# Row maxima of the next pass ahead of a step's values, and query and output turns within the passes

## The diff under test

Three things move in the list of stages for two key tiles; nothing is computed differently. In passes 0 and 1 `maxima` stands directly behind `probs`, ahead of `values` (and `norm`), as it does in pass 2 already. The `qturn` stages of the next pass move from the boundary into the last step of a pass, two of them ahead of `norm j 0`; `norm j 1` moves behind the maxima of the next pass's second step, `query 1` and `qstack` move to earlier places, and `project 0`, `settle 0` and `norm 2 0` stand later. GpSimd adds the projection's bias to the second batch's rows (`x1_bias(1)`) behind `qstack 3` instead of behind `keys 1 1`.

```diff
-probs 0 0 1, values 0 0 0, maxima 1 1, kturn 1 0, qturn2 1 0,
-probs 0 1 0, turn x1T 1, values 0 0 1, maxima 1 2, keys 1 1, qturn2 1 1,
-probs 0 1 1, values 0 1 0, maxima 1 3, qturn2 1 2, kturn 1 1, query 1, qstack 2, norm 0 0, values 0 1 1,
-qturn2 1 3, qturn 2 0, qturn 2 1, qturn 2 2, qturn 2 3,
-probs 1 0 0, maxima 2 0, norm 0 1,
-probs 1 0 1, values 1 0 0, maxima 2 1, qturn2 2 0,
-probs 1 1 0, values 1 0 1, maxima 2 2, qturn2 2 1,
-probs 1 1 1, values 1 1 0, maxima 2 3, qturn2 2 2, qstack 3, norm 1 0, values 1 1 1, qturn2 2 3,
-qturn 3 0, qturn 3 1, qturn 3 2, qturn 3 3,
-probs 2 0 0, maxima 3 0, norm 1 1,
-probs 2 0 1, maxima 3 1, values 2 0 0, qturn2 3 0, turn oxT 0,
+probs 0 0 1, maxima 1 1, values 0 0 0, kturn 1 0, qturn2 1 0,
+probs 0 1 0, turn x1T 1, maxima 1 2, keys 1 1, values 0 0 1, qturn2 1 1, query 1, qstack 2,
+probs 0 1 1, maxima 1 3, values 0 1 0, qturn2 1 2, kturn 1 1, norm 0 0, qturn 2 0, qturn 2 1, values 0 1 1,
+qturn 2 2, qturn 2 3, qturn2 1 3, qstack 3,
+probs 1 0 0, maxima 2 0,
+probs 1 0 1, maxima 2 1, norm 0 1, values 1 0 0, qturn2 2 0,
+probs 1 1 0, maxima 2 2, values 1 0 1, qturn2 2 1,
+probs 1 1 1, maxima 2 3, values 1 1 0, qturn2 2 2, qturn 3 0, qturn 3 1, norm 1 0, values 1 1 1,
+qturn 3 2, qturn 3 3, qturn2 2 3,
+probs 2 0 0, maxima 3 0,
+probs 2 0 1, maxima 3 1, norm 1 1, values 2 0 0, qturn2 3 0, turn oxT 0,
 probs 2 1 0, maxima 3 2, values 2 0 1, qturn2 3 1,
-probs 2 1 1, maxima 3 3, values 2 1 0, project 0, qturn2 3 2, settle 0, norm 2 0, values 2 1 1,
-qturn2 3 3,
-probs 3 0 0, norm 2 1,
-probs 3 0 1, values 3 0 0, turn x2T 0,
+probs 2 1 1, maxima 3 3, values 2 1 0, qturn2 3 2, project 0, qturn2 3 3,
+probs 3 0 0, settle 0, norm 2 0, values 2 1 1,
+probs 3 0 1, norm 2 1, values 3 0 0, turn x2T 0,
...
-                        if K == 2 and at[1] == K - 1:
-                            x1_bias(at[0])
-                            if at[0] == 0:
-                                for u in range(FREE_UNITS):
-                                    split_unit(u)
+                        if K == 2 and tuple(at) == (0, K - 1):
+                            x1_bias(0)
+                            for u in range(FREE_UNITS):
+                                split_unit(u)
                     elif stage == "qstack":
                         query_stack(*at)
+                        if K == 2 and at[0] == 2 * B - 1:
+                            x1_bias(1)
```

## What the kernel has to compute

```python
qh = _heads(q, Wq, bq)
kh = _heads(k, Wk, bk)
vh = _heads(v, Wv, bv)
attn_raw = jnp.einsum('bhqd,bhkd->bhqk', qh, kh) * SCALE
attn = jnp.where(attn_mask, -jnp.inf, attn_raw)
attn = jax.nn.softmax(attn, axis=-1)
x = jnp.einsum('bhqk,bhkd->bhqd', attn, vh)
x = x.transpose(0, 2, 1, 3).reshape(q.shape[0], q.shape[1], D)
return x @ Wp + bp
```

## The kernel as it stood

| | |
|---|---|
| median of 3 runs | 347.43 us (347.34 to 352.95) |
| the profiled execution's own time | 344.84 us |
| its span | 343.1 us |
| mean granted TensorE clock | 0.922 of full speed |
| TensorE (PE) busy | 295.6 us, 86% |
| VectorE (DVE) busy | 241.1 us, 70% |
| ScalarE (ACT) busy | 152.1 us, 44% |
| GpSimd (POOL) busy | 85.9 us, 25% |
| chain that ended last | PE 64%, DVE 19%, ACT 7% |

### Profiler output for the unedited kernel

How to read it: one execution, slowest core, us unless ns; L and a number is a source line. 1 busy time by engine, 2 the same in 40 slices (tenths; PEclk the granted TensorE clock), 3 DMA queues, 4 the chain that set the end, 5 groups by cost and what they waited for, 6 DMA issues and landing times.

```text
span 343.1 us, 5468 instructions
## 1 busy us (share of the span) xinstructions
PE 295.6 (86%) x1909; PEld 240.0 (70%) x1909; DVE 241.1 (70%) x606; ACT 152.1 (44%) x281; POOL 85.9 (25%) x114
## 2 busy tenths in 40 slices
PE   5496996989799888898698979979999999999790
PEld 5385896868556544555357959868889899999680
DVE  6775569689958467668265994977766766567946
ACT  1538461230865564762674324324444444444320
POOL 3602140591505760300000000135434343000000
PEclk9989898765989989879899989999999999999996
DMA  7724210032000040200000000021111100000101
GB/s 228 222 73 93 63 41 21 3 92 62 2 0 2 0 124 0 61 3 1 2 0 0 2 0 3 0 61 58 37 50 46 32 0 1 3 0 2 61 5 65
DMA packets 18867, 13.02 MB, mean 38 GB/s; under 512 B 3856, under 2 KB 18704, under 8 KB 18704
## 3 DMA queue, kind: packets, MB, share of 16 engines
q1 hardware_dynamic: 18832, 12.60, 12.5%
HBM read 11.54 MB, written 1.05 MB: 37 GB/s over the span
## 4 chain that ended last, share of the span: by engine, by line
PE 64%; DVE 19%; ACT 7%; issue 3%; DMA 3%; SPq 2%; POOL 1%; ACTq 0%; DVEq 0%
PE bank L1313 26%; PE bank L1580 19%; DVE mx L1137 5%; PE bank L1520 4%; ACT pr L853 3%; PE bank L1421 3%; PE bank L1477 3%; PE bank L1495 2%; PE bank L1330 2%; DMA raw<-in_L_attn_Wqkv 2%; PE bank L1530 1%; DVE xr L967 1%; DVE st L939 1%; DVE qt L1217 1%; DVE xr L1229 1%
## 5 line engine op out<-in xcount | busy, mean ns | idle before, releaser
L873 ACT ACTIVATE xtf<-bank 128x512 f32<-128x512 f32 x48 | 28.7, 598 | 81.4 <-PE bank L1313 81.4
L1212 DVE TENSOR_TENSOR mterm<-xtf 128x512 f32<-128x512 f32 x48 | 35.4, 738 | 35.8 <-ACT xtf L873 35.6
L1137 DVE TENSOR_REDUCE mx<-bank 128x2 f32<-128x512 f32 x64 | 39.9, 685 | 16.4 <-PE bank L1477 16.4
L1580 PE MATMUL bank<-weH,qt 128*128 128x256 f32 x192 | 38.8, 285 | 3.9 <-DVE qt L1217 3.6
L1580 PEld LDWEIGHTS bank<-weH,qt 128*128 128x128 f32 x192 | 31.4, 190 | 6.8 <-DVE qt L1217 5.3
L1217 DVE TENSOR_TENSOR qt<-mterm,qt 128x512 fp32r<-128x512 f32 x48 | 34.2, 712 | 1.6
L649 POOL CAST weH<-raw 128x512 fp32r<-128x512 f32 x12 | 9.3, 772 | 99.0 <-PE bank L1580 99.0
L881 ACT ACTIVATE qt<-xtf 128x512 fp32r<-128x512 f32 x48 | 30.4, 633 | 1.5
L1229 DVE SCALAR_TENSOR_TENSOR xr<-bank,comb,xr 128x256 f32<-128x256 f32 x64 | 26.7, 476 | 1.9 <-PE bank L1580 1.9
L1580 PE MATMUL bank<-weL,qt 128*128 128x256 f32 x96 | 27.1, 282 | 0.0
L1313 PE MATMUL bank<-xtH,weH 128*128 128x512 f32 x48 | 19.3, 403 | 0.0
(11 more groups left out here) (229 smaller groups left out, 733.4 us busy)
## 6 DMA issues: line engine op xcount, KB each, us to landing
raw<-in_L_ffn_w SPq DMA_DIRECT2D x48, 128.0 KB, 2.2
xr<-in_x SPq DMA_DIRECT2D x8, 128.0 KB, 3.8
share<-in_mask_Bx1xSxS_bk SPq DMA_DIRECT2D x1, 1024.0 KB, 7.3
out<-xr SPq DMA_DIRECT2D x4, 256.0 KB, 2.5
raw<-in_L_attn_Wqkv SPq DMA_DIRECT2D x3, 256.0 KB, 6.7
cx<-in_ctx SPq DMA_DIRECT2D x2, 256.0 KB, 2.9
raw<-in_L_xattn_Wk SPq DMA_DIRECT2D x2, 128.0 KB, 3.9
raw<-in_L_xattn_Wv SPq DMA_DIRECT2D x2, 128.0 KB, 4.8
```

What stands on the lines that cost most here:

```text
L873: act.activation(HID[:, n % 2, :], bank("h", n)[:, :], ACT.Relu).then_inc(s["act_emptied"], 1)
L1137: dve.tensor_reduce(m["mx"][:, i, first:first + 3:2, 0], bank("smax", j, i, n)[:, :].rearrange("p (h k) -> p h k", h=2), AX.X, ALU.max).th ...
L1212: chain(dve.tensor_tensor(HLOW[:, n % 2, :], HID[:, n % 2, :], HID[:, n % 2, :], ALU.mult))
L1580: ins = pe.matmul(y, {"H": HHI, "L": HLO}[x_][:, n % 2, i * P:(i + 1) * P], expert_weights(y_, u)[:, D:2 * D], start=(k == 0 and p == 0 an ...
```

## Expected

In attention passes 0 to 2 a loop through six banks, no full engine, sets the pace. Steps give 1.5 to 3 us, boundaries 2.5 to 3.5: 4 to 6.5 of 347.43 us, so 342.5 us, range 337.5 to 346.5.

## Timing with the edit

New time over old: 1.0235, so slower.

| | before | after |
|---|---|---|
| median | 347.51 us (4 runs) | 356.36 us (354.15 to 360.18, 4 runs) |
| profiled execution | 344.84 us, span 343.1 | 354.21 us, span 352.4 |
| mean granted TensorE clock, same execution | 0.922 | 0.899 |

The ratio is 1.0235, with a 95% interval of 1.012 to 1.035: slower, though not surely by over 2%.

The account below looks back on a forecast made before the run.

Parts of the forecast that it names:

- the one on the output turns: Boundaries of attention passes: two turns moved behind maxima lose about 1 us of wait each; norm 0 of pass 1 gains none.
- The maxima ahead of the values: Attention passes 0 and 1: taking values out of the bank loop saves 0.25 to 0.5 us in each of six steps, 1.5 to 3 us.
- The loop through the ring of banks: Attention passes 0 to 2: no engine is full; a loop through six banks sets the pace, 3.90 us a step.
- The 1.3 us for the stacking on GpSimd: Pass boundaries: TensorE's 1.3 us wait for stacking goes, as the bias no longer precedes it.
- The rival named for slower: Evacuations and waiting maxima hold back values and output turns; each of 12 steps grows 0.3 us, to 351 us; slower: chance 0.05.

## Afterwards

### Why the prediction was wrong

The forecast was 342.5 us, 4 to 6.5 us less than before; it took 356.36 us, by the ratio 2.35% more than before.

**The main cause** is that the moved stages open waits of TensorE, the longest ahead of the output turns (stage `norm j g`: ScalarE copies the summed values out of their bank, TensorE turns the copy), and that TensorE then runs its matmuls at half clock. With `values j 1 1` issued ahead of three of those turns, into the waits, and all else of the change kept, the kernel took 348.65 us, a ratio of 1.0037 (0.998 to 1.0094) to the kernel before, against 1.0235 for the change as made.

The loss is in part the waits themselves and in part the clock. The attention, from the first scores to the first routing matmul, took 91.30 us instead of 84.75 in the profiled executions. With small matmuls of no use issued into four of the waits, TensorE was at half clock there for 17.1 us, as in the kernel before, and the attention took 88.00: 3.25 of the 6.55 us stayed, in one profiled execution of each. A straight-line fit of the time against the mean clock, over 53 runs of eight kernels, says much the same: at equal clock the changed kernel stands 4.2 us above the kernel before (351.6 against 347.4, estimates with a standard error of about 1.1), and its mean clock of 0.890 instead of 0.920 makes the other 4.0 us, at 1.3 us for each 0.01. But the split is rough: with the maxima alone moved, small matmuls in the waits raised the mean clock from 0.886 to 0.920 and took 7.5 us off, which is 2.2 us for each 0.01. Issuing the values ahead takes the first part away (347.1 at equal clock) and some of the second (clock 0.908).

**Where the wait comes from.** The step that failed is the one on the output turns. The prediction counted about 2 us less wait there: the second turn of a pass, `norm j 1`, was to lose about 1 us in two passes as it moves behind maxima, and the first turn, `norm j 0`, was to gain nothing in pass 1. That the first turns could wait longer, it put at nothing in its sum. All these waits together, 6.7 us, were to shrink and grew to 9.0. An output turn needs ScalarE's copy of the summed values, and ScalarE takes its work in the order of the list. Before, TensorE came to `norm 0 0` at 112.34 without any wait, the copy having started at 110.10:

```profile
110.10 0.62 ACT L864 ACTIVATE tmp<-bank 128x512 f32<-128x512 f32 x1
```

```profile
112.34 0.60 PE L1530 MATMUL bank<-ident,tmp 128*128 128x128 f32 x4
...
134.51 0.66 PE L1530 MATMUL bank<-ident,tmp 128*128 128x128 f32 x4 [1.18 <-ACT tmp L864]
...
160.52 0.66 PE L1530 MATMUL bank<-ident,tmp 128*128 128x128 f32 x4 [1.18 <-ACT tmp L864]
```

What covered it were the 24 matmuls of `query 1`, about 3.1 us from 109.39 on. The change moves them a step earlier. TensorE is then at the turn while ScalarE still copies a query tile and two key tiles out of their banks; ScalarE's timeline and TensorE's, after:

```profile
113.92 0.60 ACT L839 ACTIVATE lin<-bank 128x512 fp32r<-128x512 f32 x1 [1.07 <-PE bank L1421]
114.42 1.08 ACT L824 ACTIVATE kt<-bank 128x512 fp32r<-128x512 f32 x2
115.37 0.62 ACT L864 ACTIVATE tmp<-bank 128x512 f32<-128x512 f32 x1
```

```profile
116.04 0.66 PE L1530 MATMUL bank<-ident,tmp 128*128 128x128 f32 x4 [1.48 <-ACT tmp L864]
116.45 0.87 PE L1421 MATMUL bank<-identr,mq 128*128 128x128 f32 x8
117.25 1.94 PE L1520 MATMUL bank<-share,vx 128*32 128x512 f32 x8
...
140.22 0.66 PE L1530 MATMUL bank<-ident,tmp 128*128 128x128 f32 x4 [1.48 <-ACT tmp L864]
...
169.97 0.66 PE L1530 MATMUL bank<-ident,tmp 128*128 128x128 f32 x4 [2.41 <-ACT tmp L864]
```

In passes 0, 1 and 2 the first output turn now waits 1.48, 1.48 and 2.41 us; it was 0, 1.18 and 1.18. In pass 1 it is two more copies of query tiles set ahead of the copy of the sums, in pass 2 the exponentials of `probs 3 0 0`. The `values j 1 1` that follow these turns in the list write another bank and wait for no copy, which is why issuing them ahead works. The second output turns did shrink in passes 0 and 1, from 0.97 each to 0.68 and 0.52, together by 0.7 us where about 2 were counted.

**The clock, which the prediction left out.** Its sum has no term for TensorE's granted clock. The changed kernel by stretches (the column before the last two is the granted clock):

```profile
114.50:117.40 2.90, 1.42 (x17) 1.29 (x20) 0.63 (x2) 1.86 (x5) 0.00 (x0) 0.97 0.00 0
117.40:120.60 3.20, 3.20 (x20) 1.53 (x16) 0.05 (x1) 1.40 (x4) 0.00 (x0) 0.50 0.00 0
120.60:124.40 3.80, 2.78 (x18) 1.74 (x17) 1.85 (x4) 3.00 (x7) 3.34 (x4) 0.95 0.00 0
124.40:130.50 6.10, 5.42 (x27) 3.05 (x27) 5.93 (x12) 2.63 (x5) 5.91 (x8) 0.50 0.15 43
130.50:141.40 10.90, 9.42 (x70) 5.57 (x69) 6.19 (x15) 7.18 (x14) 3.12 (x3) 0.97 0.24 74
141.40:154.40 13.00, 11.79 (x61) 7.54 (x54) 6.42 (x15) 6.23 (x12) 3.71 (x4) 0.50 0.14 40
```

The clock falls to its lower level, 1.2 GHz, near 117 after the wait of 1.48, near 124 after several short waits, and near 141 after the second 1.48, where it stays for 13 us. Eight `values` matmuls that last 1.07 us at the full 2.4 GHz last 1.94 there. The time at half clock between the first scores and the first routing matmul, from the granted clock in pieces of half a microsecond, is 30.7 us after and 17.1 before. Filling the waits with small matmuls, the order unchanged, brought it back to 17.1 us in the profiled run and that stretch from 91.30 to 88.00 us. The Trainium skill, "TensorE: Matmul & The Clock Gate", section "A second HAM failure mode: psum-queue depth-cycling", describes a kernel whose matmul groups cycle through PSUM banks with short idles between them, so that the clock swings between its two levels. The trace agrees: waits of 1.5 us and less stand before all three falls.

**The maxima ahead of the values.** The prediction took 1.5 to 3 us from them, six steps at 0.25 to 0.5. With the maxima moved alone and small matmuls in three waits the kernel took 347.6 us on the mean, where the kernel before with the same matmuls took 345.9: no gain. The step was sized by the wrong pair of rows: 3.90 us from maxima to maxima, while from scores to scores the kernel before already did a plain step in 3.64 (125.73 to 129.37); after it is 3.63. The loop through the ring of banks only moves its wait from the scores into the maxima.

**What was right.** The 1.3 us for the stacking on GpSimd went, though the scores then wait 1.4 us more for ScalarE's copies of the turned queries. VectorE's and ScalarE's work stayed the same. The rival named for slower had evacuations ahead of the output copies holding the turns back; that happened, but not as every step growing by 0.3 us (a plain step took 3.63), and its 351 us held nothing for the clock.

**What stays open.** The long waits ahead of the turns aren't the only way into half clock. With the maxima moved alone the waits for output copies were 6.7 us, as in the kernel before, and yet it took 355.08 us at a clock of 0.886, with 34.1 us of the attention at half clock instead of 17.1. New waits of 0.80 and 0.68 us ahead of maxima stand at two of the falls; another fall has no wait just ahead of it. Small matmuls in three waits undo the loss (ratio 1.0007), so the clock is its cause, but which waits lower it isn't shown one by one. Some of the differences lie outside the attention: over the eight profiled kernels its first scores start at 88.1 to 90.4 us, and what follows the first routing matmul takes 170.2 to 174.5 us with 17.7 to 17.9 us of idle time of TensorE in each. The changed kernel's 1.15 and 1.6 us there are within that, and no run isolates them.

### What to carry to other kernels

When work is moved out of a place in an in-order list, look at what it covered there: query matmuls that seemed to belong anywhere hid a copy on another engine. For every wait of TensorE, search the list behind it for matmuls that need nothing of what it waits for and set them ahead; here three such exchanges were worth 7 us (355.6 to 348.7 on the mean). And price a wait on TensorE with the clock that follows it, not by its own length alone.

### What the hardware showed unexpectedly

In the changed kernel two waits of 1.48 us and some shorter ones were followed by 22 us at half clock in 117 to 155 us, and in one of these stretches the clock stayed low for 13 us although TensorE was busy for 11.79 of them. Executions of one and the same program differ by it: the changed kernel took 354.2 us at a mean clock of 0.90 and 358.5 at 0.869. With only the maxima moved, 44 small matmuls of no use in three waits turned a ratio of 1.0257 to the kernel before into 1.0007.
